# GpSimd waits for each quarter of a weight block's low part before it issues the next one

**Profiler page.** The page is one execution under the profiler, slowest core; times in us unless marked ns, Lnnn a source line. Parts: engine busy times, 40 slices in busy tenths (PEclk is TensorE's granted clock), DMA queues, the critical chain, the costliest instruction groups (busy, mean ns, idle before and its releaser), DMA issues.

```text
span 533.6 us, 12545 instructions; the slowest of 8 cores (527.9 to 533.6 us)
## 1 busy us (share of the span) xinstructions
PE 504.5 (95%) x4260; PEld 436.6 (82%) x4260; DVE 388.8 (73%) x775; ACT 340.5 (64%) x893; POOL 158.3 (30%) x217
## 2 busy tenths in 40 slices
PE   1999999999899999999999999999999999999983
PEld 1888887879897877889988988788998878789963
DVE  3659879796557869986648777987648758876686
ACT  3679487864439657776537758875559648773431
POOL 0170130434014244242534413341344044003130
PEclk9999999999899999999999999999999999999998
DMA  8535443321433213321343132431341323200200
GB/s 225 196 109 148 135 144 120 110 80 41 149 109 119 75 50 115 120 80 41 111 148 120 54 118 56 152 119 41 94 155 61 120 79 109 72 2 1 88 1 18
DMA packets 15118, 51.83 MB, mean 97 GB/s; under 512 B 1808, under 2 KB 2032, under 8 KB 15056
## 3 DMA queue, kind: packets, MB, share of 16 engines
q1 hardware_dynamic: 15056, 51.03, 30.1%
HBM read 50.79 MB, written 0.23 MB: 96 GB/s over the span
## 4 chain that ended last, share of the span: by engine, by line
PE 81%; DVE 7%; issue 4%; DMA 3%; POOL 2%; ACT 1%; DVEq 0%; SPq 0%; POOLq 0%; ACTq 0%
PE ps L567 11%; PE ps L734 9%; PE ps L553 8%; PE ps L758 8%; PE ps L555 7%; PE ps L554 7%; PE ps L594 5%; PE ps L595 5%; PE ps L600 5%; PE ps L657 3%; DMA stage<-weights 2%; PE ps L574 2%; PE ps L582 2%; PE ps L581 2%; PE ps L573 2%
## 5 line engine op out<-in xcount | busy, mean ns | idle before, releaser
L529 POOL TENSOR_TENSOR w_low<-stage,w_high 128x256 fp32r<-128x256 f32 x152 | 114.2, 785 | 170.8 <-ACT w_high L840 166.8
L849 ACT ACTIVATE probs<-ps,minus_max 112x112 f32<-112x112 f32 (+1 forms) x258 | 116.2, 497 | 30.6 <-DVE minus_max L1067 27.4
L840 ACT ACTIVATE w_high<-stage 128x1024 fp32r<-128x1024 f32 x78 | 83.0, 1071 | 29.0 <-DMA stage<-weights 19.8
L516 POOL TENSOR_TENSOR rstd<-var_eps,minus_half 112x1 f32<-112x1 f32 x30 | 21.5, 716 | 178.3 <-DVE var_eps L985 178.3
L1067 DVE TENSOR_REDUCE minus_max<-ps 112x2 f32<-112x750 f32 x64 | 58.0, 931 | 11.7 <-PE ps L734 11.2
L567 PE MATMUL ps<-ident,probs 112*125 112x112 f32 (+1 forms) x518 | 63.7, 270 | 2.6 <-DVE probs L1085 1.3
L567 PEld LDWEIGHTS ps<-ident,probs 112*125 112x125 f32 (+1 forms) x518 | 59.7, 175 | 7.4 <-issue 5.4
L594 PE MATMUL ps<-hT_high,w_high 128*128 128x224 f32 x256 | 64.4, 277 | 0.7 <-issue 0.5
L595 PE MATMUL ps<-hT_high,w_low 128*128 128x224 f32 x256 | 63.8, 275 | 0.0
L849 ACT ACTIVATION_READ_ACCUMULATOR probs<-ps,minus_max 112x1 f32 x258 | 60.7, 238 | 0.0
L1001 DVE TENSOR_TENSOR w_low<-stage,w_high 128x1024 fp32r<-128x1024 f32 x40 | 49.4, 1238 | 15.1 <-ACT w_high L840 15.1
(11 more groups left out here) (134 smaller groups left out, 1077.0 us busy)
## 6 DMA issues: line engine op xcount, KB each, us to landing
stage<-weights SPq DMA_DIRECT2D x78, 512.0 KB, 3.8
event_rows<-rows SPq DMA_DIRECT2D x14, 384.0 KB, 5.1
probs<-weights SPq DMA_DIRECT2D x4, 512.0 KB, 9.5
values<-ctx_t SPq DMA_DIRECT2D x2, 376.0 KB, 5.5
values<-weights SPq DMA_DIRECT2D x1, 512.0 KB, 12.6
kT<-weights SPq DMA_DIRECT2D x1, 512.0 KB, 13.2
X<-x SPq DMA_DIRECT2D x1, 224.0 KB, 8.7
values<-rows SPq DMA_DIRECT2D x1, 224.0 KB, 4.2
```

The costliest lines, as they stand in the source:

```text
L529: last = nc.gpsimd.tensor_tensor(WL[:, slot_of(n), cc], stages[stage_of(n)][:, cc], WH[:, slot_of(n), cc].bitcast(F32), ALU.subtract)
L840: return nc.scalar.activation(o, i, ACT.Copy)
L849: last = nc.scalar.activation(p, s, ACT.Exp, bias=least, scale=scale, accum_out=total)
```

**Starting point.**

- time, median of 3 runs: 535.48 us (534.87 to 538.49)
- profiled execution: 535.71 us, span of the slowest core 533.6 us
- spans of the 8 cores: 527.9 to 533.6 us, granted TensorE clock 0.992 to 0.996
- TensorE busy: 504.5 us, 95% of the span
- VectorE busy: 388.8 us, 73%
- ScalarE busy: 340.5 us, 64%
- GpSimd busy: 158.3 us, 30%, 217 instructions
- low parts on GpSimd: 156 quarters of 128x256
- chain that ended last: TensorE 81%, VectorE 7%, issue 4%, DMA 3%, GpSimd 2%

**Computes.**

```python
for i in range(DEPTH):                       # 4 layers, x is 16 x 112 x 256, context 16 x 375 x 192
    h = _ln(x, ln1_g[i], ln1_b[i])
    q, k, v = jnp.split(h @ w_qkv[i], 3, axis=-1)
    x = _mha(_heads(q), _heads(k), _heads(v)) @ w_sa_o[i] + b_sa_o[i] + x     # 16 heads of 64
    h = _ln(x, ln2_g[i], ln2_b[i])
    k, v = jnp.split(context @ w_kv[i], 2, axis=-1)
    x = _mha(_heads(h @ w_q[i]), _heads(k), _heads(v)) @ w_ca_o[i] + b_ca_o[i] + x
    h = _ln(x, ln3_g[i], ln3_b[i])
    x = jax.nn.gelu(h @ w_ff1[i] + b_ff1[i], approximate=False) @ w_ff2[i] + b_ff2[i] + x
...
tok = input_tokens @ W_proj + b_proj         # then attention of prev_states over tok,
u = jax.nn.sigmoid(concat @ W_u + b_u)       # and gates of 256 columns on concat(ps_n, in_n)
r = jax.nn.sigmoid(concat @ W_r + b_r)
cand = jnp.tanh(jnp.concatenate([r * ps_n, in_n], axis=-1) @ W_n + b_n)
return _ln((1.0 - u) * prev_states + u * cand, g_out, beta_out)
```

**Modification.** After each of the first three quarters of a low part GpSimd now raises a semaphore, and it waits for that semaphore before it issues the next quarter. The last quarter raises the block's own semaphore as before. The hold for the norm operation stays as it is.

```diff
-    dve_step = sem("dve_step")
+    dve_step, piece_done = sem("dve_step"), sem("piece_done")
...
-            norm_due = 0
+            norm_due = pieces = 0
...
                     for c0 in range(0, BLK, PIECE):
                         cc = slice(c0, c0 + PIECE)
                         last = nc.gpsimd.tensor_tensor(WL[:, slot_of(n), cc], stages[stage_of(n)][:, cc],
                                                        WH[:, slot_of(n), cc].bitcast(F32), ALU.subtract)
+                        if c0 + PIECE < BLK:
+                            pieces += 1
+                            last.then_inc(piece_done, 1)
+                            pool.wait_ge(piece_done, pieces)
                     last.then_inc(w_split[stage_of(n)], 1)
```

**Effect.** Slower: a run takes 0.56% more time than it did.

The changed kernel takes 539.56 us, the kernel before 537.04 us (medians of 20 runs each). The ratio is 1.0056, with a 95% interval from 1.0042 to 1.0070: slower by 0.56%, 3.0 us. The forecast was +1.3 us on 535.48 us. (In five of the 20 runs before and four of the 20 after the cores of a die ran slower; the medians include these runs, the ratios do not.)

A forecast was written before the change was run, and what follows sets the result against it. The prediction took TensorE, busy 95% of the span, to bound the kernel where the change acts. 535.5 + 1.5 (two low parts) + 0.2 (queued operations) gave about 537.2 us, less slack 536.8 us, range 534.4 to 539.8 us.

The forecast's parts named there:

- TensorE bounds the kernel, and most of what GpSimd loses falls into its idle time: TensorE is busy 95% of the span; nearly all of GpSimd's 29 us loss falls into its 179 us of idling.
- A wait costs 0.25 us, a low part 0.75 us: In each of GpSimd's 39 low parts, a quarter costs 0.25 us more and a low part 0.75 us.
- Two low parts lie on the path, 1.5 us in sum: The chain of waits passes low parts at 128 and 262 us; each pays 0.75 us in full, 1.5 us in sum.
- Bias and power operations queued behind may add 0.2 us: Smaller delays of bias and power operations queued behind low parts may add 0.2 us.
- The row of 3.81 us for a low part: A low part 1.0 us over the usual, read as VectorE's operation already running between two quarters.
- Less what slack hides: Deduction for slack at the end of the sum, taking about 537.2 us to 536.8 us.
- There is little to win by the gaps, perhaps 1 us: Gain if GpSimd's unbroken row of quarters holds VectorE up: perhaps 1 us; faster by over 1% given 0.03.
- Late stages could add up to 543 us: Weight stages given back later delay transfers and high parts; a quarter of 29 us reaching TensorE gives 543 us; slower by over 1%: 0.13.

**Why the prediction was right in its direction and too small by more than half.**

The main cause: the three waits make GpSimd end each low part 0.56 us later (3.38 us against 2.82 us), and TensorE pays for that at a few places, in two ways. One is plain lateness: what GpSimd gives out comes later than TensorE or VectorE needs it. The other is collisions: operations of VectorE and of GpSimd that can't run beside each other now meet. With a delay of 0.44 us behind the four quarters of each low part, which leaves the quarters in their place, the kernel's time did not rise clear of noise (ratio 0.9985, 0.9962 to 1.0007), while the span of a core, as a mean over the eight cores, rose from 532.3 to 533.0 us. With the same delay ahead of the quarters, and no wait between them, the kernel lost 0.35% (0.20 to 0.51%), and the mean span rose to 533.9 us, from 532.4 us in those rounds. So where the quarters lie made about half of that loss. In the changed kernel the mean span is 534.8 us; how its loss divides between lateness and collisions was not measured. Waits in five of the 39 low parts alone gave the whole loss, 0.55% (0.30 to 0.80%).

- "TensorE bounds the kernel, and most of what GpSimd loses falls into its idle time": right. GpSimd's low parts took 39 x 0.56 = 22 us more and the kernel lost 3.0 us.
- "A wait costs 0.25 us, a low part 0.75 us": too high. It was 0.19 us and 0.56 us. The price came from a wait behind a short operation at the start of the kernel, which left GpSimd idle for 0.21 us; behind a quarter it was 0.13 to 0.14 us.
- "Two low parts lie on the path, 1.5 us in sum": this is the step that failed. The chain of the kernel before shows only what ended last; at other places there was less slack than the delay. TensorE lost 0.4 us near 34 us on most cores, as ScalarE waits for the end of the first low part before it can write a buffer; on all eight cores 0.7 us near 238 us, where two operations of VectorE take 1.56 us behind a low part in place of 0.73 us, and 0.4 us near 415 us, where a multiplication by VectorE takes 1.51 us in place of 1.09 us. None of the three was counted. At one of the two places that were counted, near 262 us, the loss was of its own size: 15 matmuls in a row, in which TensorE waits for normed rows, took 2.65 us on five of the eight cores and at most 3.24 us before, and 3.22 to 4.70 us after. At the other, near 128 us, it can't be read off.
- The chains of the changed kernel pass through the first low part on all 8 cores, one near 250 us on six and one near 328 us on five. Five times 0.56 us is 2.8 us, close to the 3.0 us measured, but that is no proof: with the delay behind the quarters the chains pass through four to six low parts as well, and by the same count that kernel would have lost 1.8 us or more.
- "Bias and power operations queued behind may add 0.2 us": the neighbourhood was right and the mechanism was missed. The forecast counted how late GpSimd's next jobs would be. It did not count VectorE's operations, which GpSimd holds up (near 131 us the change makes a 1.23 us subtraction take 1.76 us): the changed kernel's VectorE is busy 3.3 us longer with the same 775 operations. The row of 3.81 us for a low part was read only as VectorE getting in between two quarters; read from the other side it says that the two engines exclude each other.
- "Less what slack hides": the forecast took 0.4 us off for this without a row that shows it. No run gives that number.
- "There is little to win by the gaps, perhaps 1 us": right for the kernel as a whole. One place did win: near 207 us TensorE waited 0.45 us for VectorE in place of 1.32 us. But it also wins there, 0.6 us and 1.2 us, when the quarters follow each other and the delay stands behind or ahead of them, so it is the shift that does it and not the gaps.
- "Late stages could add up to 543 us": that did not come, since the loss was paid at a few places and not at each low part.

The Trainium skill, page "SBUF — State Buffer", section "SBUF: two separate sides", says that a VectorE operation with two SBUF inputs and a GpSimd operation that reads SBUF share a port pair as an exclusive lock, so that the one that starts first has it for the whole instruction and "the other fully blocks". This case's trace agrees for the subtraction of VectorE (1.76 us behind a quarter that had just begun, 1.23 us behind one about to end), and also for the way back: GpSimd's bias addition took 1.72 us behind it where it takes 0.73 us alone.

What stays open: with waits in five low parts the loss was 0.55%, with waits in the other 34 alone 0.23% (0.01 to 0.45%), and the two add up to more than the whole; slack shared between them would do that, but was not shown. One more subtraction of 192 columns ahead of each low part, which moved the quarters by the same 0.56 us, cost 1.12% (0.69 to 1.55%) in only five runs, two of which were 4 us above the rest; whether work hurts more than waiting is not settled. Near 128 us VectorE's subtraction collides on all cores, but behind it TensorE waits for a weight transfer, and the kernel with waits in the other 34 low parts, which has no collision there, has TensorE as late. Near 262 us the loss goes up to 2 us on single cores, and there VectorE's subtraction fell inside GpSimd's low part (4.25 us and more on three cores); but that low part began up to 1.2 us late on some cores of a kernel, too, in which GpSimd waits only for the quarter before the one just issued and which lost nothing. So how much of it the change did is open.

**What to carry to other kernels.**

On an engine that is idle two thirds of the time a delay is not free and not paid at each place: count the places where the slack behind it is smaller than the delay, not only those on the chain that ended last, and compare TensorE's waits place by place, as some may shrink (1.32 us to 0.45 us here). When two engines exclude each other, ask where an operation ends up against the other engine's next one; there a delay ahead of the work and the same delay behind it have different prices. If an engine has to wait for itself, one wait that stays a step behind what it has just issued cost nothing here (ratio 0.9981, 0.9961 to 1.0002), while waits for the last operation cost 0.56%.

**What the runs showed of the hardware.**

- GpSimd's wait for the end of its own quarter left it without work for 0.13 to 0.14 us, less than the 0.21 us behind its short set of a tile at the start. With the lost overlap of the quarters it was 0.19 us.
- VectorE needs no pause in GpSimd's queue to get in between two of its operations: before the change a low part near 252 us already took 3.81 us in place of 2.82 us with such an operation inside, and the pauses did not shorten that (4.44 us, 0.63 us more).
- A collision goes on: VectorE's subtraction was held for 0.53 us behind GpSimd's quarter, GpSimd's bias addition 1.0 us behind that (as it was before the change, only later), and VectorE's cast 0.53 us behind the bias addition.
